# Graph network, first stages: the read-in tile by tile on 16-bit edge counts, the first pair's scores laid into it, and one GpSimd step moved one recurrent round later

### Which function is being tuned?

```python
x, adj = normal((64, 128, 128)), bernoulli(0.03125, (64, 128, 128)).astype(int32)

# layer 0: attention
Wh = x @ W;  e = leaky_relu((Wh @ a1)[:, :, None] + (Wh @ a2)[:, None, :], 0.2)
e = where(adj == 0, NEG_INF, e)
x = layernorm(x + softmax(e, axis=2) @ Wh)

# layer 1: three gated recurrent rounds
A = (adj != 0)
for i in range(3):
    m = h @ weight[i]
    h = gru_cell(A.T @ m, h, w_ih, w_hh, b_ih, b_hh)
x = layernorm(x + h)

# layer 2: attention as in layer 0, with the mask adj > 0, then elu
# layer 3: scores with one of four vectors, chosen by adj == 1, 2, 3, 4
```

### What was edited?

Each tile is now a step of its own in the read-in, in place of each pair. ScalarE writes the 16-bit counts first, and VectorE reads those instead of the int32 counts for A1 and Z2. For even tiles ScalarE writes 5 minus the count, cut at 0, and undoes it when it evicts the transposed counts, so that CT of even tiles is ScalarE's and CT of odd tiles is VectorE's. A ring slot is free when ScalarE has read it. Of the 16 Z0 masks, 4 are made in the read-in, 4 in attention round 1, and 4 each at the head of rounds 2 and 3. The scores and features of the first pair are computed by TensorE between tiles 11 and 14 in PSUM banks of their own, and their scaling and row maximum follow in the read-in. The weights are transposed behind tile 1 and multiplied behind tile 6. The scaled high halves WR and HW move from ScalarE to VectorE, the copy VR to GpSimd. GpSimd's last first_low comes behind recurrent round 1 instead of round 0.

```diff
@@ sync: ring slots
             if g >= RING:
-                eng.wait_ge(I["a1"], at(g, RING))
-                eng.wait_ge(I["z2"], at(g, RING))
                 eng.wait_ge(I["cat"], at(g, RING))
@@ new helpers
+        def score_bank(g):
+            return (4 if g < 2 else 0) + g % 2
+        def feature_bank(g):
+            return (6 if g < 2 else 2) + g % 2
+        def counts(k):
+            return WK[:, 6 + k % 2, 0:GW // 2].bitcast(F16)
+        def by_scalar(g):
+            return g % 2 == 0
@@ tensor
-            eng.wait_ge(s_lo, 5)
-            eng.wait_ge(I["z0"], ALL)
-            eng.wait_ge(I["kev"], ALL)
-            eng.wait_ge(I["xtl"], ALL)
-            for i in range(PAIRS):
+            for g in range(NG):
+                in_tile(g)
+                if g == 1:
+                    weights_transposed()
+                if g == 6:
+                    weight_products()
+                if g == 11:
+                    eng.wait_ge(s_lo, 5)
+                if g in (11, 12):
+                    first_scores(g - 11)
+                if g in (13, 14):
+                    first_features(g - 13)
+            eng.wait_ge(I["kea"], ALLP)
+            eng.wait_ge(I["kev"], ALLP)
+            for i in range(1, PAIRS):
                 first_attention(i, lambda k: k <= i)
@@ scalar
+            def in_tile(k):
+                if k < NG:
+                    eng.wait_ge(s_in[k % RING], arrived(k))
+                    eng.wait_ge(I["kt"], at(k, 2))
+                    eng.wait_ge(I["a1"], at(k, 2))
+                    eng.wait_ge(I["z2"], at(k, 2))
+                    if by_scalar(k):
+                        eng.activation(counts(k), adjacency(k), ACT.Relu, bias=five[:, 0:1], scale=-1.0).then_inc(I["cat"], 1)
+                    else:
+                        copy(counts(k), adjacency(k)).then_inc(I["cat"], 1)
+                if k > 0:
+                    g = k - 1
+                    if by_scalar(g):
+                        eng.wait_ge(I["kt"], at(g))
+                        eng.activation(CT[:, g, :], PS[:, g % 2, 0:GW // 2].bitcast(F16), ACT.Relu, bias=five[:, 0:1],
+                                       scale=-1.0).then_inc(I["kea"], 1)
+                    eng.wait_ge(I["tr"], at(g))
+                    copy(TP[:, g, 0, :], PS[:, 2 + g % 2, :]).then_inc(I["xth"], 1)
...
+                if i in (2, 3):
+                    for g in range(i * 4, i * 4 + 4):
+                        no_edge(g)
...
+                    if i == 1:
+                        for g in range(4, 8):
+                            no_edge(g)
+                        for u in range(2):
+                            first_small(2 + u)
...
+                if k in (4, 5, 9, 10):
+                    no_edge((4, 5, 9, 10).index(k))
+                if k in (NG - 3, NG - 2):
+                    first_small(k - NG + 3)
@@ vector
+            def in_tile(k):
+                if k < NG:
+                    none, most = (KINDS + 1.0, ALU.is_ge) if by_scalar(k) else (0.0, ALU.is_le)
+                    eng.wait_ge(I["cat"], at(k))
+                    eng.tensor_scalar(A1[:, k, :], counts(k), none, None, ALU.not_equal).then_inc(I["a1"], 1)
+                    eng.tensor_scalar(Z2[:, k, :], counts(k), none, ONE_F8, most, ALU.mult).then_inc(I["z2"], 1)
+                if k > 0:
+                    g = k - 1
+                    if not by_scalar(g):
                         eng.wait_ge(I["kt"], at(g))
-                        eng.tensor_scalar(CT[:, g, :], PS[:, u, 0:GW // 2].bitcast(F16), KINDS + 1.0, 0.0, ALU.min, ALU.max).then_inc(I["kev"], 1)
...
+                        eng.tensor_scalar(CT[:, g, :], PS[:, g % 2, 0:GW // 2].bitcast(F16), KINDS + 1.0, 0.0, ALU.min, ALU.max).then_inc(I["kev"], 1)
+                    eng.wait_ge(I["xth"], at(g))
+                    tt(TP[:, g, 1, :], PS[:, 2 + g % 2, :], TP[:, g, 0, :], ALU.subtract).then_inc(I["xtl"], 1)
...
+                if k == NG - 1:
+                    first_max(0)
@@ gpsimd
-            gru_round(0)
+            for j in range(2):
+                gru_round(j)
             first_low(PAIRS - 1)
-            with eng.Fori(1, LAST_ROUND - 1) as j:
+            with eng.Fori(2, LAST_ROUND - 1) as j:
                 gru_round(j)
```

More of the change, by code:

```diff
@@ L75, in graph_kernel @@
         mhalf = sb("mhalf", [P, 1], F32)
+        five = sb("five", [P, 1], F32)
         mone = sb("mone", [P, 1], F32)
@@ L165, in graph_kernel @@
         s_hi = sem("s_hi")
+        s_wr = sem("s_wr")
+        s_vr = sem("s_vr")
         s_lo = sem("s_lo")
@@ L181, in graph_kernel @@
         TAIL = " y bn part sqr agg pw rstd shift norm tr"
-        I = sems("in", "a1 z0 z2 cat kt kev tr xth xtl")
+        I = sems("in", "a1 z0 z2 cat kt kev kea tr xth xtl")
         G0 = sems("g0", "e wh pt pv small leaky gmx exp ptev whev rden ht th tl" + TAIL)
@@ L378, in _, with in_tile @@
             credit(eng, L3, "e pv")
[L380 to L393, removed]
+            eng.wait_ge(s_id, 9)
+            def in_tile(g):
+                u = g % 2
+                eng.wait_ge(I["cat"], at(g))
+                eng.wait_ge(I["kea"] if by_scalar(g) else I["kev"], at(g // 2, 1))
+                bank = PS[:, u, 0:GW // 2].bitcast(F16)
+                for b in range(GB):
+                    last = eng.transpose(bank[:, cols(b)], counts(g)[:, cols(b)], idh[:])
+                last.then_inc(I["kt"], 1)
+                eng.wait_ge(I["xtl"], at(g, 2))
+                x_transpose(flat(X[:, g]), 2 + u).then_inc(I["tr"], 1)
             def weights_transposed():
@@ L410, in weight_products @@
                 last.then_inc(s_prod, 1)
[L412 to L417, removed]
             def first_transpose(g):
@@ L428, in first_transpose, with first_features, first_scores @@
                 x_transpose(flat(X[:, g]), state_bank(g, 4)).then_inc(S["tr"], 1)
+            def first_features(g):
+                S, k = G0, feature_bank(g)
+                eng.wait_ge(S["whev"], at(g, 2))
+                for b in range(GB):
+                    last = pair_product(PS[:, k, cols(b)], TP[:, g, 0, cols(b)], TP[:, g, 1, cols(b)],
+                                        WR[:, 0, :], WR[:, 1, :])
+                last.then_inc(S["wh"], 1)
+            def first_scores(g):
+                S, k = G0, score_bank(g)
+                eng.wait_ge(S["leaky"], at(g, 2))
+                eng.wait_ge(I["z0"], at(g))
+                mm(PS[:, k, :], maskI[:], Z0(g), start=True, stop=False)
+                eng.wait_ge(I["xtl"], at(g))
+                th, tl = TP[:, g, 0, :], TP[:, g, 1, :]
+                pair_product(PS[:, k, :], U2[:, 0, :], U2[:, 1, :], th, tl, start=False)
+                for b in range(GB):
+                    last = pair_product(PS[:, k, cols(b)], TP[:, g, 0, cols(b)], TP[:, g, 1, cols(b)],
+                                        U1[:, 0, :], U1[:, 1, :], start=False)
+                last.then_inc(S["e"], 1)
             def first_attention(i, live):
@@ L434, in first_attention @@
                         first_transpose((i - 4) * 2 + u)
-                if live(1):
+                if live(1) and i > 1:
                     for u in range(2):
[L437 to L442, removed]
+                        first_features((i - 1) * 2 + u)
                 if live(0):
                     for u in range(2):
[L445 to L453, removed]
+                        first_scores(i * 2 + u)
                 if live(1):
@@ L475, in features @@
                 S = G2
+                if k == 0:
+                    eng.wait_ge(s_vr, 1)
                 for u in range(2):
@@ L671, in _ @@
                 eng.dma_start(dst, src, allow_slow_non_contiguous=True).then_inc(s_w, 16)
-            credit(eng, I, "cat xth z0")
+            credit(eng, I, "cat xth z0 kea")
             credit(eng, G0, "small exp ptev ht th")
@@ L678, in _ @@
             eng.preload_act_table(ACT.Exp)
+            eng.wait_ge(s_id, 1)
             def copy(o, i, scale=1.0):
@@ L686, in weights_transposed @@
                 copy(rawT[:, 0:NRAW * P], PS[:, 4:7, :].rearrange("p a b -> p (a b)")[:, 0:NRAW * P]).then_inc(s_rawTc, 1)
[L687 to L690, removed]
             def weight_products():
@@ L725, in first_state, with no_edge @@
+            def no_edge(g):
+                eng.wait_ge(I["a1"], at(g))
+                eng.activation(Z0(g), A1[:, g, :], ACT.Copy, bias=1.0, scale=-1.0).then_inc(I["z0"], 1)
             def first_state(g):
@@ L729, in first_state, with first_small @@
                 copy(TP[:, g, 0, :], PS[:, state_bank(g, 4), :]).then_inc(S["th"], 1)
+            def first_small(g):
+                S, u = G0, g % 2
+                eng.wait_ge(S["e"], at(g))
+                eng.wait_ge(S["gmx"], at(g, 2))
+                eng.wait_ge(S["exp"], at(g, 2))
+                copy(WK[:, 4 + u, :], PS[:, score_bank(g), :], 0.2 / WS).then_inc(S["small"], 1)
             def first_attention(i, live):
```

(73 more changed lines are left out.)

### What did one profiled run look like?

How to read it: one execution, slowest core, us unless ns; L and a number is a source line. 1 busy time by engine, 2 the same in 40 slices (tenths; PEclk the granted TensorE clock), 3 DMA queues, 4 the chain that set the end, 5 groups by cost and what they waited for, 6 DMA issues and landing times.

```text
span 545.2 us, 10868 instructions
## 1 busy us (share of the span) xinstructions
PE 456.2 (84%) x3131; PEld 314.6 (58%) x3131; DVE 436.0 (80%) x990; ACT 408.6 (75%) x974; POOL 322.2 (59%) x400
## 2 busy tenths in 40 slices
PE   2667999968979999999999799877789996787761
PEld 1555878854535555555555455436678885676661
DVE  2995799994578888888889989885459998777972
ACT  2884788865758888666667698986799999737774
POOL 1000088989746666666666656774104888898772
PEclk9986999988979999999999989996899998786975
DMA  9960004352433323333331000000000000002232
GB/s 226 289 161 1 1 3 78 40 79 51 67 77 59 58 58 59 58 58 58 58 59 19 3 1 0 1 2 0 1 0 2 1 2 1 1 1 59 77 99 80
DMA packets 79633, 26.57 MB, mean 49 GB/s; under 512 B 53472, under 2 KB 79584, under 8 KB 79584
## 3 DMA queue, kind: packets, MB, share of 16 engines
q1 hardware_dynamic: 78096, 25.25, 21.7%
q10 hardware_dynamic: 1488, 0.72, 0.5%
HBM read 9.18 MB, written 4.19 MB: 25 GB/s over the span
## 4 chain that ended last, share of the span: by engine, by line
PE 32%; DVE 20%; POOL 14%; ACT 13%; issue 9%; POOLq 0%; DVEq 0%; ACTq 0%
PE PS L360 31%; DVE WK L961 5%; POOL ipow L1285 5%; DVE stats L971 4%; ACT WK L789 3%; POOL X L1297 3%; ACT WK L773 2%; ACT WK L895 2%; POOL WK L1324 2%; POOL WK L1321 2%; DVE HT L1138 2%; DVE mdif L976 1%; ACT TP L681 1%; ACT WK L681 1%; DVE stats L1170 1%
## 5 line engine op out<-in xcount | busy, mean ns | idle before, releaser
L1285 POOL TENSOR_TENSOR ipow<-pvar,half 128x8 f32<-128x8 f32 x32 | 56.1, 1754 | 140.7 <-DVE pvar L961 140.7
L360 PE MATMUL PS<-TP,HW 128*128 (+1 forms) x432 | 112.8, 389 | 11.3 <-DVE WK L961 10.3
L360 PE MATMUL PS<-WK,CW 128*128 128x512 f16 x432 | 111.0, 385 | 0.0
L1321 POOL TENSOR_TENSOR WK<-HT,WK 128x512 f32<-128x512 f32 x48 | 62.6, 1303 | 57.5 <-ACT WK L824 54.4
L681 ACT ACTIVATE WK<-PS 128x512 f32<-128x512 f32 (+1 forms) x128 | 71.3, 600 | 16.4 <-PE PS L360 11.1
L1324 POOL TENSOR_TENSOR WK<-WK 128x512 f32<-128x512 f32 x48 | 74.1, 1544 | 3.8
L360 PEld LDWEIGHTS PS<-WK,CW 128*128 128x128 f16 (+1 forms) x432 | 43.0, 99 | 53.1 <-issue 3.9
L1148 DVE TENSOR_TENSOR TP<-HT,TP (+1 forms) x48 | 57.3, 1194 | 19.1 <-ACT TP L681 17.7
L360 PEld LDWEIGHTS PS<-TP,HW 128*128 128x128 f16 x432 | 41.1, 99 | 52.9 <-DVE TP L1148 11.6
L1297 POOL TENSOR_SCALAR X<-WK,rstd,shift 128x128 f32<-128x128 f32 x128 | 70.5, 566 | 1.7
L370 PE MATMUL PS<-idf,X 128*128 128x128 f32 x256 | 42.7, 303 | 22.2 <-POOL X L1297 7.8
(11 more groups left out here) (124 smaller groups left out, 1004.2 us busy)
## 6 DMA issues: line engine op xcount, KB each, us to landing
WK<-in_adj_dram SPq DMA_DIRECT2D x16, 256.0 KB, 5.3
X<-in_x_dram SPq DMA_DIRECT2D x16, 256.0 KB, 5.5
out_dram<-WK SPq DMA_DIRECT2D x16, 256.0 KB, 2.3
NP<-TP SPq DMA_TRANSPOSE x48, 3.1
NP<-in_L_gnn_w_ih_dram ACTq DMA_DIRECT2D x1, 192.0 KB, 4.3
NP<-in_L_gnn_w_hh_dram ACTq DMA_DIRECT2D x1, 192.0 KB, 5.7
NP<-in_L_gnn_weight_dram ACTq DMA_DIRECT2D x1, 192.0 KB, 6.8
NP<-in_L_gnn_W_dram ACTq DMA_DIRECT2D x2, 64.0 KB, 3.1
```

The lines of the kernel that those rows point to most:

```text
L360: return eng.matmul(o, lhsT, rhs, start=start, stop=stop, skip_group_check=True)
L1285: tt(ipow[:, h, :], pvar[:, h, :], half[:], ALU.pow).then_inc(S["pw"], 1)
L1321: tt(WK[:, 10 + u, :], HT[:, g, :], WK[:, 6 + u, :], ALU.subtract).then_inc(GR["d"], 1)
```

### What were the times without the change?

| what | value |
|---|---|
| median of three runs | 548.31 us (546.64 to 548.43) |
| profiled execution | 547.02 us, span 545.2 us |
| busy share of the span: TensorE, VectorE, ScalarE, GpSimd | 84%, 80%, 75%, 59% |
| VectorE busy in 20 to 30, 30 to 40, 40 to 50 us | 9.71, 9.51, 6.26 us of 10 |
| VectorE busy in each 10 us from 60 to 120 us | 9.83 to 9.90 us |
| granted TensorE clock in 40 to 50 us, 50 to 60 us | 0.51, 0.98 |
| DMA in 20 to 30, 30 to 40, 40 to 50 us | 291, 140, 0 GB/s |
| last feature load issued, median from issue to landing | 30.32 us, 5.5 us |
| TensorE busy and granted clock in 140 to 150 us | 10.00 of 10 us, 1.00 |
| TensorE busy and granted clock in 150 to 154 us | 0.37 of 4 us, 0.86 |
| TensorE busy and granted clock in 154 to 160 us | 5.97 of 6 us, 0.52 |
| TensorE busy and granted clock in 172 to 190 us | 17.98 of 18 us, 1.00 |

### Did it help?

Run time went down by 1.7%.

The changed kernel takes 538.35 us (median of four runs, 537.60 to 538.56) against 547.55 us before (median of four), a ratio of 0.983 with a 95% interval of 0.981 to 0.985. It is faster by 9.2 us; the profiled spans are 545.2 and 535.8 us.

What follows compares the result with a forecast made beforehand. Loads, then VectorE, were to bound it up to 47 us, and VectorE alone from 60 us through the first attention. 11 - 1.5 + 5.7, about 15 us, less 1 us for new waits: 14 us faster, 534.5 us (528.5 to 541.5).

Steps and rivals of the forecast that it cites:

- Step 1: Read-in into first attention: exponentials start near 41 us, second pair's maximum near 48 instead of 59.20 us; 11 us gained.
- Step 2: First attention: the masks at the head of rounds 2 and 3 delay the exponentials, 1.5 us back.
- Step 3: Recurrent start: GpSimd's changed order removes TensorE's idle time, 3.7 us, and 2 us of the slow-clock stretch; 5.7 us.
- 1 us for new waits: Whole kernel: deduction of 1 us from the summed gain of about 15 us, leaving 14 us.
- The other side: ScalarE stalls read-in in lockstep with VectorE, masks cost 2 us more per attention round: about 551 us; slower: 0.03.

### Why was the prediction right on the whole, and which of its terms were mis-sized?

The prediction said 534.5 us (528.5 to 541.5), 14 us faster; the kernel takes 538.35 us, 9.2 us faster. The direction and the two places of the gain were right. All three terms of its sum had the wrong size, and one had the wrong cause.

**The main cause of the gain is two things of like size.** One is GpSimd's order. With this order alone in the kernel before, the kernel took 543.25 us against 547.68 us, 4.4 us less; with it put back in the changed kernel, it took 543.89 us, 5.5 us more than 538.35 us. The other is the rest of the change, which alone brought 547.68 us to 543.89 us, 3.8 us. The ratios, 0.9915 and 0.993, together give 1.55% of the 1.7% measured.

**Step 1: the second pair's maximum comes 11 us earlier. It came 7.4 us earlier.** It began at 51.80 us instead of 59.20 us, where 48 us had been predicted; the first exponentials began at 46.03 us, where 41 us had been predicted. The prediction took VectorE's work as the limit, had it done by 41 us with the first pair's work laid in, and let the attention run from there. VectorE did lose the work that was named (eight kinds of 687 ns, and 131 ns on each A1). With the read-in by tile but without the laid-in pair it was through at 41.50 us, and TensorE began the attention at 41.85 us; with the pair laid in it was through only at 47.73 us. Two things were overlooked there:

- TensorE made the first of the laid-in scores from 34.76 us to 37.70 us, at a clock of 0.50 to 0.59, ahead of the next tile's transposes. ScalarE waited 2.00 us for these, and VectorE behind it 2.12 us.
- VectorE has the first pair's maximum (44.07 to 46.54 us) ahead of the last tile's kinds, and TensorE may not write its score banks until these are read. So TensorE was idle for 3.84 us, began the second pair at 47.24 us, which is where it had begun the first pair before (47.42 us), and took 4.73 us for that pair's scores in place of 3.07 us, with a clock of 0.50 from 48 to 50 us.

So part of what the laid-in round gained was paid back at the seam. By the third maximum's place the laid-in pair was worth 2.9 us and the read-in by tile 2.4 us; without the laid-in pair the kernel took 540.94 us, and that this is slower than 538.35 us rests on the medians, as the intervals overlap.

**Step 2: the masks in rounds 2 and 3 cost 1.5 us. VectorE's lead fell by 2.1 us there, but not by the masks.** It fell from 7.4 us at the second pair's maximum to 5.3 us at the third's. With the masks behind the exponentials, round 2 lasted 9.65 us from the second reduction to the third, as with the masks ahead. With all masks on idle GpSimd it lasted 9.65 us too, and the whole stretch from the first reduction to the third 17.77 us, against 17.78 us. Nor was it TensorE's late start: with VectorE's last tile also put ahead of the first maximum, the stretch took 15.54 us, but all of that gain lies between the first and the second reduction, and round 2 still lasted 9.64 us.

What the traces show is that the 7.4 us were never there for TensorE. Its products of the first pair (the matmuls on the transposed exponentials) began 4.6 us earlier than before (53.30 against 57.89 us) and those of the second pair 4.6 us earlier (60.89 against 65.46 us): between them it takes 7.57 us in the kernel before, and 7.59 us in the changed one and in each of these three variants. The prediction had VectorE alone as the limit from 60 us on, but in the kernel before TensorE too is busy for 9.61 to 9.97 us of each 10 us from 60 to 110 us. The prediction followed VectorE's maximum, which had come forward more than TensorE's work, and in round 2 it fell back towards it. TensorE's start decides how early both come.

By how much the time falls when it starts earlier wasn't resolved: 538.31 us, and 537.36 us before that step, with intervals of 0.6% to either side. That the masks do cost time where the pair is not laid in (VectorE waits 3.31 us there behind them) is argued from one timeline and wasn't tried.

**Step 3: the hole and the slow clock at the recurrent start, 5.7 us back. 3.6 us came back.** The mechanism was right: the last low halves kept round 1's ready value waiting, and behind them the lead rises from 5.3 to 8.9 us. The step missed that TensorE, arriving at full clock, would now be ahead of GpSimd's norms a round earlier. Before, its clock was at 0.63 from 126 to 130 us, and it did not find GpSimd late. The changed kernel shows both sides of the new hole (windows of 4 us: busy us of TensorE, weight loads, VectorE, ScalarE, GpSimd, then granted clock, DMA share, GB/s):

```profile
130.00:134.00 4.00, 4.00 (x26) 2.18 (x24) 1.38 (x1) 0.97 (x2) 3.84 (x5) 1.00 1.22 135
134.00:138.00 4.00, 1.53 (x10) 0.63 (x8) 3.87 (x6) 3.61 (x8) 1.48 (x1) 0.83 0.00 0
138.00:142.00 4.00, 4.00 (x17) 1.91 (x16) 2.79 (x4) 2.93 (x7) 2.87 (x2) 0.75 0.00 0
```

TensorE is busy for 1.53 of 4 us, and the clock is below 1.00 in that window and the next. The other profiled kernels agree, one execution each (the clock is that of the slowest window of 4 us within the last 14 us ahead of the first recurrent state; the last column is the time from the first to the ninth recurrent state):

| kernel | clock on entry | TensorE's idle times over 0.9 us, first to ninth state | first to ninth state |
|---|---|---|---|
| before | 0.63 | none behind the first state, 3.66 us later | 41.67 us |
| before, with GpSimd's new order alone | 0.50 | none | 36.34 us |
| changed, masks behind the exponentials | 0.56 | none | 36.47 us |
| changed, masks on GpSimd | 0.66 | 0.99 us, then 1.70 us | 37.90 us |
| the same, last tile ahead of the first maximum | 0.58 | 0.98 us, then 1.71 us | 37.86 us |
| changed | 1.00 | 2.47 us | 38.10 us |
| changed, first pair not laid in | 1.00 | 2.63 us | 38.24 us |
| changed, GpSimd's old order | 1.00 | 2.47 us, then 3.30 us | 42.51 us |

Without the new hole the order shortened this stretch by 5.3 us, near the 5.7 us of the prediction; with it, by 3.6 us. So 1.8 us were paid back at the recurrent start. The masks behind the exponentials change nothing in the recurrent rounds, and yet their profiled execution has no hole. With 1.00 on entry the hole was there in full in all three, with 0.50 to 0.66 it was 1 us or none; the clock at the end of the attention was not varied by itself.

The sum as it came out in the spans: 7.4 - 2.1 + 3.6, and 0.5 us more in all that follows, 9.4 us. The prediction's 1 us for new waits was too small: the largest of the new waits, 3.84 us and 2.47 us of TensorE's time, stand at the two seams, ahead of the second pair's scores and behind the first recurrent state. The other side that it named, ScalarE in lockstep with VectorE at each tile, hardly cost anything: of VectorE's 8.2 us of waits for ScalarE's counts, 4.9 us came ahead of 11 us and 0.4 us after 30 us.

### What carries over to other kernels?

When a stage's prologue is laid into the stage ahead, follow each engine's program order across the seam: here TensorE was idle for 3.84 us behind one maximum that stood ahead of the last tile's eviction; with the two exchanged it was idle for 2.81 us, and the second maximum came 2.2 us sooner after the first. Measure the lead on the engine that sets the pace: VectorE's maximum was 7.4 us ahead where TensorE was 4.6 us ahead, and 4.6 us was nearer to what stayed. When a gain brings an engine earlier to a later stage, ask which slower engine it will then find unready; a stretch at half clock may have been hiding that wait. And an engine that looks guilty because it has extra work in the long round (ScalarE's masks) is acquitted cheaply by giving that work to an idle engine and measuring the stage again.

### What did the runs show of the hardware that was not expected?

- VectorE's one-source operation of 512 columns in SBUF took 292 ns from 16-bit to 16-bit (A1) and 423 ns from 16-bit to 8-bit (Z2), the same as from 32-bit to either (423 and 422 ns). Z2 differs from A1 by its 8-bit output and by a second arithmetic step; no run changed one without the other, so that the output is what kept Z2 from gaining is likely but not shown.
- GpSimd made a 128x512 16-bit mask in 0.71 us (mean of 16) with all masks on it, where ScalarE took 0.64 us; in this work it was little slower.
- TensorE's clock was at 0.50 (1.2 GHz) after stretches with much idle time, as from 48 to 50 us behind 3.84 us of it. Six matmuls of 128x512 took 2.72 us behind the 2.47 us of idle time at the recurrent start, and 1.47 us at full clock (at 156.91 us). The clock does not always fall at once: with the first pair not laid in, the same six took 1.53 us behind 2.63 us of idle time, and only the six behind them took 2.77 us. The Trainium skill ("TensorE: Matmul & The Clock Gate", The HAM clock gate) has just two levels, with the low one as the state that activity releases; the 0.50 and 1.00 of the windows agree.
